# W_proj products at the end of their iteration, first expert group ahead of the last feed-forward steps, expert sum as three contiguous additions

**Profile.** How to read it: one execution, slowest core, us unless ns; L and a number is a source line. 1 busy time by engine, 2 the same in 40 slices (tenths; PEclk the granted TensorE clock), 3 DMA queues, 4 the chain that set the end, 5 groups by cost and what they waited for, 6 DMA issues and landing times. The chain is left out here.

```text
span 2385.0 us, 71088 instructions
## 1 busy us (share of the span) xinstructions
PE 2203.8 (92%) x24726; PEld 1861.9 (78%) x24726; DVE 1805.9 (76%) x3495; ACT 1587.0 (67%) x3210; POOL 1895.0 (79%) x1681
## 2 busy tenths in 40 slices
PE   6279999999999999999999999999999998588598
PEld 6158888888888888888888888888888887477354
DVE  7647777777777777777777777777777776477798
ACT  2557777777777777777777777777777774366375
POOL 5379888888888888888888888888888884344487
PEclk9989999999999999999999999999999999799799
DMA  6010000000000000000000000000000000233132
GB/s 203 23 32 14 25 24 24 24 24 24 24 24 26 26 30 27 25 24 24 24 24 24 24 24 24 24 24 24 24 24 24 24 23 6 70 106 93 53 92 84
DMA packets 117090, 88.93 MB, mean 37 GB/s; under 512 B 6601, under 2 KB 108113, under 8 KB 117042
## 3 DMA queue, kind: packets, MB, share of 16 engines
q1 hardware_dynamic: 108434, 84.12, 11.6%
q10 hardware_dynamic: 8448, 4.20, 0.6%
q0 software_dynamic: 160, 0.02, 0.0%
HBM read 67.07 MB, written 21.23 MB: 37 GB/s over the span
## 5 line engine op out<-in xcount | busy, mean ns | idle before, releaser
L669 PE MATMUL bank<-arena 128*128 128x128 f32 (+1 forms) x7168 | 934.7, 275 | 2.1 <-ACT arena L905 0.8
L669 PEld LDWEIGHTS bank<-arena 128*128 128x128 f32 (+1 forms) x7168 | 806.9, 178 | 20.0 <-DVE arena L1121 1.2
L905 ACT ACTIVATE arena<-bank 128x512 f32<-128x512 f32 (+1 forms) x768 | 422.7, 595 | 264.7 <-PE bank L700 184.8
L905 ACT ACTIVATE arena<-bank,wun 128x512 f32<-128x512 f32 x512 | 345.7, 689 | 30.3 <-POOL arena L1324 26.7
L1188 DVE TENSOR_TENSOR arena<-bank,mask 128x512 f16<-128x512 f32 x256 | 177.0, 692 | 150.7 <-PE bank L691 148.4
L691 PEld LDWEIGHTS bank<-arena 128*128 128x128 f16 x5632 | 233.9, 98 | 58.7 <-issue 2.4
L691 PE MATMUL bank<-arena 128*128 128x64 f16 x5632 | 258.9, 193 | 2.8 <-ACT arena L905 2.1
L700 PE MATMUL bank<-ident,arena 128*128 128x128 f32 x1536 | 226.1, 277 | 37.7 <-ACT arena L905 17.8
L700 PEld LDWEIGHTS bank<-ident,arena 128*128 128x128 f32 x1536 | 173.1, 142 | 55.3 <-issue 22.0
L995 ACT CAST Tp<-bank 128x64 f16<-128x64 f32 x384 | 82.7, 215 | 192.3 <-PE bank L736 192.3
L913 ACT CAST arena<-bank 128x512 f16<-128x512 f32 x256 | 150.9, 590 | 46.2 <-PE bank L691 46.2
(11 more groups left out here) (289 smaller groups left out, 5462.0 us busy)
## 6 DMA issues: line engine op xcount, KB each, us to landing
alb<-scratch_al SPq DMA_DIRECT2D x64, 512.0 KB, 4.0
arena<-in_L_attn_x SPq DMA_DIRECT2D x8, 512.0 KB, 3.9
scratch_hT<-arena ACTq DMA_DIRECT2D x16, 256.0 KB, 6.9
hT<-scratch_hT SPq DMA_DIRECT2D x64, 64.0 KB, 3.7
xt<-in_L_attn_x SPq DMA_DIRECT2D x64, 64.0 KB, 1.8
scratch_xp<-xpt SPq DMA_DIRECT2D x64, 64.0 KB, 1.5
arena<-in_L_attn_x SPq DMA_DIRECT2D x16, 256.0 KB, 2.8
arena<-scratch_xp SPq DMA_DIRECT2D x16, 256.0 KB, 3.4
```

The costliest lines, as they stand in the source:

```text
L669: ins = mm(ps(name, f)[:, j * P:j * P + P], lhs(h), rhs(h), start=(j == 0), stop=(j == HH - 1), skip_group_check=True)
L905: a_.activation(hh(dst, f), ps(name, f), func, scale=scale).then_inc(read(name), 1)
```

**Timings so far.**

| what | value |
|---|---|
| time, median of 3 runs | 2386.63 us (2386.37 to 2388.53) |
| the profiled execution | 2386.97 us, span 2385.0 us |
| PE, PEld busy | 2203.8 us (92%), 1861.9 us (78%) |
| DVE, ACT, POOL busy | 1805.9 (76%), 1587.0 (67%), 1895.0 (79%) |
| granted TensorE clock, mean of the span | 0.98 |
| feed-forward loop, W_proj blocks (L1686) | first at 2061.08 us, sixteenth at 2203.37 us |
| GpSimd weighting (L1484), x64 | 1904 ns each |
| second routing (L1516 to L1530 after the first group's sums) | 2237.34 to about 2251.4 us |

**Computes.**

```python
def _L0_attn_ref(x, ...):
    h = gated_delta_net(rms_norm(x), ...)      # earlier stages
    x = x + h
    m = rms_norm(x)
    y = jnp.square(jax.nn.relu(m @ W_fc)) @ W_proj     # 128 -> 512 -> 128
    return x + y
def _L0_ffn_ref(tokens, gate_w, expert_w, expert_b, combine_w):
    probs = jax.nn.softmax(tokens @ gate_w.T, axis=-1)         # 8 experts
    top2_w, top2_idx = jax.lax.top_k(probs, 2)
    expert_out = jax.nn.silu(jnp.einsum('nh,edh->ned', flat, expert_w) + expert_b[None, :, :])
    gathered = jnp.take_along_axis(expert_out, flat_idx[:, :, None], axis=1)
    mixed = jnp.sum(gathered * flat_w[:, :, None], axis=1)
    return mixed @ combine_w.T
x = x + _L0_attn_ref(_layernorm(x), ...)
x = x + _L0_ffn_ref(_layernorm(x), ...)
```

**Modification.** In the feed-forward loop the W_proj products of an iteration stand at its end on TensorE instead of at its start, and h2 has two buffers. TensorE, ScalarE and GpSimd do the first expert group (`last_body(0, 0)`) ahead of iteration NG + 3; the first two loads of transposed tokens are issued inside the feed-forward loop. VectorE's feed-forward body is as it was. The sum over the eight experts is made by three additions over contiguous halves for two tiles at once, in place of one reduction with a stride for each tile.

```diff
+        def drain(eng, body, lag, last_body):
+            def with_last(g, k):
+                if isinstance(g, int) and g == NG + 3:
+                    last_body(0, 0)
+                body(g, k)
+            groups(eng, with_last, lag, NG)
+        def rest(eng, body, lag):
+            for g in range(1, 4):
+                body(g, g % 2)
+            with eng.Fori(4, NG - 3, 2) as g0:
+                body(g0, 0)
+                body(g0 + 1, 1)
+            for g in range(NG - 2, NG + lag):
+                body(g, g % 2)
...
-            h1, h2 = cutt(NF * GW), cutt(NF * GW)
+            h1, h2 = cutt(NF * GW), pair(NF * GW)
...
-            act_o, wtd = ([cutt(EW) for _ in range(GRP)] for _ in range(2))
+            act_o = [cutt(EW) for _ in range(GRP)]
+            wtd2 = pair(2 * EW)
+            wtd = [wtd2[j // 2][:, j % 2 * EW:(j % 2 + 1) * EW] for j in range(GRP)]
...
+                    if isinstance(g, int) and g == NG:
+                        for p in range(2):
+                            sp.wait_ge(sem(f"tT_out{p}"), 16)
+                            sp.dma_start(t4(tT4[p]), gsl(tT_d, p)).then_inc(sem(f"e_tT{p}"), 16)
...
-                groups(pool, body, 5, NG)
-                groups(pool, body, 0, NG)
+                drain(pool, body, 5, expert)
+                rest(pool, expert, 0)
...
-                        for j in range(GRP):
+                        for j in range(0, GRP, 2):
                             t = g * GRP + j
-                            dve.wait_ge(sem("e_wtd"), t + 1)
+                            dve.wait_ge(sem("e_wtd"), t + 2)
+                            x = wtd2[j // 2].rearrange("p (t n) -> p t n", t=2)
+                            v.tensor_tensor(x[:, :, 0:EW // 2], x[:, :, 0:EW // 2], x[:, :, EW // 2:EW], ALU.add).then_inc(sem("e_add"), 1)
+                            dve.wait_ge(sem("e_add"), t + 1)
+                            v.tensor_tensor(x[:, :, 0:EW // 4], x[:, :, 0:EW // 4], x[:, :, EW // 4:EW // 2], ALU.add).then_inc(sem("e_add"), 1)
                             if j == 0:
                                 wait(dve, sem("e_mTp"), g - 1)
-                            v.tensor_reduce(mix4[k][:, j * P:j * P + P], wtd[j].rearrange("p (e d) -> p d e", e=NE),
-                                            AX.X, ALU.add).then_inc(sem("e_mix"), 1)
+                            dve.wait_ge(sem("e_add"), t + 2)
+                            v.tensor_tensor(mix4[k][:, j * P:j * P + 2 * P].rearrange("p (t n) -> p t n", t=2),
+                                            x[:, :, 0:P], x[:, :, P:2 * P], ALU.add).then_inc(sem("e_mix"), 2)
                             if j == 2 and within(g - 1):
                                 residual(g - 1, 1 - k)
...
-                                wait(act, sem("m_pj"), g - 2)
+                                wait(act, sem("m_pj"), g - 3)
-                            a_.activation(h2[:, cols], h1[:, cols], ACT.Square).then_inc(sem("m_h2"), 1)
+                            a_.activation(h2[k][:, cols], h1[:, cols], ACT.Square).then_inc(sem("m_h2"), 1)
...
-                groups(act, body, 5, NG)
-                expo(1)
-                groups(act, body, 1, NG)
+                drain(act, body, 5, expert)
+                expo(1)
+                rest(act, expert, 1)
...
                 def body(g, k):
-                    if within(g - 3):
-                        pe.wait_ge(sem("m_h2"), NF * (g - 2))
-                        wait(pe, sem("m_x1"), g - 3)
-                        for t in range(GRP):
-                            for j in range(NF):
-                                ins = mm(bank[6][:, t * P:t * P + P], h2[:, j * GW + t * P:j * GW + (t + 1) * P], wpj[:, j, :],
-                                         start=(j == 0), stop=(j == NF - 1))
-                        ins.then_inc(sem("m_pj"), 1)
                     if within(g - 2):
...
                         ins.then_inc(sem("m_lgp"), 1)
-                groups(pe, body, 5, NG)
-                pe.wait_ge(sem("m_relu"), NF * NG)
-                pe.wait_ge(sem("m_mTl"), NG)
-                pe.wait_ge(sem("m_x1"), NG)
+                    if within(g - 3):
+                        pe.wait_ge(sem("m_h2"), NF * (g - 2))
+                        wait(pe, sem("m_x1"), g - 3)
+                        for t in range(GRP):
+                            for j in range(NF):
+                                ins = mm(bank[6][:, t * P:t * P + P], h2[1 - k][:, j * GW + t * P:j * GW + (t + 1) * P], wpj[:, j, :],
+                                         start=(j == 0), stop=(j == NF - 1))
+                        ins.then_inc(sem("m_pj"), 1)
...
                         pe.wait_ge(sem(f"e_tT{k}"), 8 * (g - k) + 16)
+                        if isinstance(g, int) and g == 0:
+                            pe.wait_ge(sem("m_relu"), NF * NG)
+                            pe.wait_ge(sem("m_mTl"), NG)
...
-                groups(pe, body, 1, NG)
+                drain(pe, body, 5, expert)
+                pe.wait_ge(sem("m_x1"), NG)
+                rest(pe, expert, 1)
```

More of the change, by code:

```diff
@@ L1429, in body @@
                         sp.dma_start(gsl(tT_d, g - 5), t4(tTs[1 - k])).then_inc(sem(f"tT_out{1 - k}"), 16)
+                    if isinstance(g, int) and g == NG:
+                        for p in range(2):
+                            sp.wait_ge(sem(f"tT_out{p}"), 16)
+                            sp.dma_start(t4(tT4[p]), gsl(tT_d, p)).then_inc(sem(f"e_tT{p}"), 16)
                 groups(sp, body, 5, NG)
+                for n in ("tT_out0", "tT_out1", "x1_out0", "x1_out1"):
+                    sp.wait_ge(sem(n), 8 * NG)
                 def body(g, k):
                     if within(g):
[L1434 to L1439, removed]
+                        if not isinstance(g, int) or g > 1:
+                            wait(sp, sem("e_hp"), 2 * GRP * (g - 1))
+                            sp.dma_start(t4(tT4[k]), gsl(tT_d, g)).then_inc(sem(f"e_tT{k}"), 16)
                     wait(sp, sem("e_ot"), g - 1)
@@ L1473, in body, with expert @@
                                          ).then_inc(sem("m_split"), 1)
-                groups(pool, body, 5, NG)
-                def body(g, k):
+                def expert(g, k):
                     if isinstance(g, int) and g * GRP in (PARTS[0][0], PARTS[1][0]):
```

**Forecast.** TensorE's feed-forward period was taken as 8.2 us work plus a 4.2 us wait for VectorE, then GpSimd's weighting as the expert pace; 46 + 3 - 23 = 26 us, a little more for the clock: 2414 us, range 2394 to 2438.

**Outcome.** Slower: a run takes 4.9% more time than it did.

| what | before | after |
|---|---|---|
| time, median | 2387.18 us (4 runs, 2386.37 to 2388.53) | 2504.72 us (4 runs, 2503.59 to 2505.91) |
| the profiled execution | 2386.97 us, span 2385.0 us | 2504.67 us, span 2503.0 us |
| granted TensorE clock, mean | 0.98 | 0.96 |
| first W_proj block starts | 2061.08 us | 2065.94 us |
| sixteenth W_proj block starts | 2203.37 us | 2270.03 us |

The ratio is 1.0491 (95% interval 1.0478 to 1.0504): 117.5 us slower, where 27 were forecast. The table locates the loss in two places. By the sixteenth W_proj block the changed kernel is 66.7 us late. Between that block and the end of the second routing nothing is won or lost (48.3 us before, 48.2 after). Then the fourteen groups up to the last weighting take 174.1 us instead of 122.8, so 12.4 us a group instead of 8.8. Behind the last weighting hardly anything changes (10.5 us to 10.7).

The account below looks back on a forecast made before the run.

Parts of the forecast that it names:

- the gap behind the products: Feed-forward loop: TensorE stands 4.2 us after each W_proj block until VectorE has written the low part mTl.
- The loss in the feed-forward loop: Period becomes 12.4 us, 3.3 more; fourteen groups make 46 us, and first products come some 3 us later.
- the expert stage, put at a gain of 23 us: Earlier second routing about 10 us, faster groups 8 us and shorter sums at the end 5 us, together 23 us.
- The products' place puts VectorE's work between two iterations of TensorE: Feed-forward loop: products last, so VectorE's sum, statistics, logits' copy and mTl delay TensorE's W_fc by 4.2 us.
- What TensorE then needs was put at 8.2 us an iteration: Feed-forward loop: TensorE busy 26.86 of 30 us, so 8.2 us per group besides the new wait.
- a little more if the clock falls in the new gaps: Feed-forward loop: a lower clock in the new gaps adds a little to the 26 us; no separate size given.
- starts about 10 us earlier: Second routing: group 0 weighted early and shorter sums ahead of it let it start about 10 us earlier.
- GpSimd's 1.9 us a tile sets the pace: Expert loop after the second routing: GpSimd's 1.9 us a tile sets the pace instead of 2.07, gaining 8 us.
- sums of 1.15 us a tile: Expert stage: new sums take about 1.15 instead of 1.9 us a tile, estimated from 0.69 us for 512 elements.
- Behind the last weighting three sums, 5.63 us: End of expert stage: three sums, 5.63 us, shrink to one pair, 2.3 us, and the last, saving 5 us.
- Slower at all, 0.90: Whole kernel: chance 0.90 of being slower by over 0.2%.

**Why the prediction was right in its direction and wrong in its size.**

The forecast was 2414 us, 27 slower; measured were 2504.7, 117.5 slower. The main cause of the outcome is in two parts of about the same weight, each shown by a run of its own: moving the W_proj products to the end of their iteration costs 70.6 us alone, and the new sum, three additions for two tiles in place of one strided reduction a tile, costs 55.1 us alone. Of the forecast's terms, only the gap behind the products came out as reckoned. The loss in the feed-forward loop was put at 49 us and was 66.7; the expert stage, put at a gain of 23 us, lost another 51.

**The products' place puts VectorE's work between two iterations of TensorE: right, and right in size.** The forecast was that TensorE stands for 4.2 us after each block of products, through VectorE's sum, statistics, two small steps and the low part of the transposed input. The trace after has the gap at 4.23 us, released by that last step.

**What TensorE then needs was put at 8.2 us an iteration, with "a little more if the clock falls in the new gaps": the term was too small.** It is 9.5 us (3.7 products, 5.8 from W_fc to the next products): the first seven or so of twelve W_fc matmuls behind the gap start 0.43 us apart, at 1.2 GHz, instead of 0.22. That makes 13.7 us where 12.4 were forecast, 1.3 us too little in each iteration. The loop lost 61.8 us between its first and sixteenth block and 4.9 before the first; forecast were 46 and 3. A further run warns against counting waits alone. In a kernel with only the products moved, VectorE wrote the low part ahead of its wait for the products. The large gap was split into two of 1.6 us, but the granted clock fell from 0.87 to 0.81, the products went from 3.7 to 5.2 us, and the time fell only from 2458.5 to 2454.3 us, not by the 35 expected. That a matmul can run at half clock after TensorE has stood is also what the Trainium skill says (page "TensorE: Matmul & The Clock Gate", section "What's actually happening"); the spacings of 0.43 and 0.22 us in this trace agree.

**The second routing "starts about 10 us earlier": this did not come.** From the sixteenth block to the end of that routing it took 48.3 us before and 48.2 after. The early weightings were there, but three things took their gain. The sixteenth block ran at low clock, 6.53 us instead of 3.85. GpSimd's early weightings collided with VectorE's normalization of the last group, which took 5.88 us for four operations instead of 1.12. And the first group's additions took 8 us, from 2296.8 to 2304.7, where the forecast had 4.6. The early group is still worth about 8 us: the same stretch took 51.1 us with only the products moved and 54.0 with only the new sum, and these 2.8 and 5.7 us are missing in the whole change. This is a difference; the early group was not run by itself.

**"GpSimd's 1.9 us a tile sets the pace", sums of 1.15 us a tile, 8 us gained: this is the step that failed outright.** The additions do take 1.21, 0.69 and 0.43 us for two tiles where nothing runs beside them, 1.17 us a tile, as estimated. But in these traces an addition with both inputs in SBUF does not proceed while GpSimd multiplies, nor the other way round. The two engines' work is then to be added, not overlapped: four weightings of 1.9 us and two sets of additions of 2.33 us make 12.3 us a group, and 12.4 were measured (174.1 us for fourteen groups), against 8.8 before. The sum is an estimate, not an exact account, as there are spots where both engines stand idle for a microsecond. The reduction that was replaced has one input, is slower by itself (1.93 us a tile), and ran beside the weighting with neither delayed. Two kernels isolate the operation: both sum in pairs of tiles and add the residual of the group before between the two pairs, and they took 2399.3 us with reductions and 2441.0 with additions, 41.7 us for the operation alone. The page "SBUF — State Buffer" of the Trainium skill (section "SBUF: two separate sides") states it as a rule: VectorE in a mode that uses both ports, or with two SBUF inputs against a GpSimd operation that reads SBUF, shares a pair of ports with GpSimd, and whichever operation starts first holds the pair for its whole duration while the other waits. The trace agrees on both sides, by 2.90 us instead of 1.21 for an addition and 5.01 instead of 3.8 for two weightings. The profile of before had a sign of it. Its reductions are not stretched, but in the second routing one `tensor_tensor` operation with both inputs in SBUF (128x448) took 1.55 us beside the weightings and 0.62 after them.

**The pairing was not priced at all.** With reductions kept and only the waits, counts and residual in pairs, the kernel was 26.9 us slower. About 14 of these come from the place of the residual, the addition that makes a group's output: behind the second pair it holds back SyncE, which issues in order, and so the next load of transposed tokens, for which TensorE then waits. With the residual between the pairs the kernel was 13.0 us slower than before instead. That remainder shows as groups of 9.07 us instead of 8.27, with TensorE waiting 0.57 us in each for the second pair of sums; that this wait is its cause was not tested. With additions the residual's place is hidden: the same move, made in the kernel with only the new sum, left the time at 2441 us (2443 without it). Costs that hide behind each other do not add up, and 26.9 is no share of the 117.5.

**"Behind the last weighting three sums, 5.63 us", 5 us saved: this failed by a misread row.** The three sums started at 2368.86 us, when the first of the last group's four weightings had ended, and ran beside the other three. The last weighting of before ended at 2374.5 us, with one sum of 1.87 us behind it. From there to the end of the span it is 10.5 us before and 10.7 after.

**Slower at all, 0.90: right, by the feed-forward loop alone.** The forecast set 23 us of gain in the expert stage against the feed-forward loss, where the new sum and the early first group together in fact cost another 46 (2504.7 us against 2458.5 with only the products moved).

**What to carry to other kernels.**

Before a cross-engine pipeline step is moved within an iteration, follow the loop through the unchanged engine too: here VectorE's in-order stream waited for the products and made TensorE's next input behind that wait, so the move closed a serial loop. Before VectorE work beside a busy GpSimd is replaced by operations with two SBUF inputs, add the two engines' undisturbed times: if the sum exceeds the period, the shorter operation can be the slower choice. Here 2.33 us for two tiles lost to 3.87, and one operation of that kind in the profile of before, at 1.55 us beside GpSimd and 0.62 without it, already showed the hold-up. Before a row of the chain of waits is priced as work that stands alone, look at what the other engines do in the same microseconds. When SyncE issues in order, anything that it waits for delays every load behind it, so a result that frees one should not be placed behind a second batch.

**What the runs showed of the hardware that was not expected.**

- Additions with one input in PSUM were not held up: 0.68 us of 128x512 beside weightings, against up to 2.4 us for 128x512 with both inputs in SBUF (0.69 undisturbed).
- A group of four `tensor_scalar` operations with one SBUF tensor and two values per partition, 1.12 us undisturbed, took 5.88 us beside weightings. A copy of 128x448 within SBUF took 1.97 us beside them in the kernel before and 0.39 us without them in the changed one. So this hold-up is not confined to two tensor inputs.
- Two waits of 1.6 us in an iteration of TensorE were granted a lower clock (0.81) than one wait of 4.2 us (0.87), with the same work and nearly the same period; the blocks behind them took 5.2 us instead of 3.7. Why the split is worse was not tested.
